# The first super-batch of the attention stage prepared tile by tile, with other PSUM banks in step 0

### What does this kernel compute?

```python
x = x + 0.5 * ffn(layernorm(x))                 # x: 16 x 256 x 128
# attention, 16 heads of 64, on a = layernorm(x)
q = einsum('bsd,hdk->bhsk', a, w_q)
k = einsum('bsd,hdk->bhsk', a, w_k)
v = einsum('bsd,hdk->bhsk', a, w_v)
z = einsum('bhqm,bhmk->bhqk', softmax(q k^T / 8), v)
x = x + (a + concat_heads(z) @ w_o)
x = x + 0.5 * ffn(layernorm(x))
```

### What does the change do?

For super-batch 0 alone: each ya tile signals its transpose, ahead of c_mul and c_add; tiles 0 and 1 are transposed to SC11, tiles 2 and 3 to SC10, and each half is rounded and subtracted by itself. Nine short matmuls that compute nothing are added on TensorE, five ahead of the transposes and four behind them. V of tiles 0 and 1 goes to the banks PT0 and PT1. In step 0, q and k of step 1 go to the banks Z and PJ without waiting for exps; their copies on ScalarE stand between the exps of the two sequences, and their subtractions on VectorE between the two inverse sums.

```diff
@@ -37,6 +37,7 @@
 
 ROW_RES, ROW_ID, ROW_WT, ROW = D, 2 * D, 2 * D + 1, 2 * D + 2
 
+WAIT_YA, WAIT_YT = 5, 4
 WAIT_X, WAIT_ROWS, WAIT_X1, WAIT_NORM = 5, (11, 8), 10, 3
 NOTOK = 2 * NT * P
 
@@ -207,6 +208,7 @@
         o_part, oT_ready, o_back_ps, o_added = sem("o_part"), sem("oT_ready"), sem("o_back_ps"), sem("o_added")
         z_lo, wo_in, wo_hi, wo_lo = sem("z_lo"), sem("wo_in"), sem("wo_hi"), sem("wo_lo")
         table_loaded = sem("table_loaded")
+        first_ya, first_yT, first_hi, first_lo = [sem(f"first_{k}") for k in ("ya", "yT", "hi", "lo")]
 
         block = ctx.enter_context(nc.Block())
 
@@ -487,11 +489,22 @@
 
 
 
-        QPS, KPS = SC[0]
         VPS = SC[1][0]
         MB = SC[1][1]
         LOGITS = MB[:, 0:BT * NE].rearrange("p (n e) -> p n e", e=NE)
         RANKS = MB[:, 0:(BT + 1) * NE].rearrange("p (n e) -> p n e", e=NE)
+
+        FIRST_YT = [SC[1][1], SC[1][0]]
+
+        def q_bank(b, s):
+
+            return Z if b == 0 and s == 1 else SC[0][0]
+
+        def k_bank(b, s):
+            return PJ if b == 0 and s == 1 else SC[0][1]
+
+        def v_bank(b, u):
+            return PT[u] if b == 0 and u < 2 else VPS
 
         def valid(b):
             return not isinstance(b, int) or 0 <= b < NSB
@@ -701,7 +714,7 @@
                 act_expert(act, E)
 
             def prep_hi(b, par):
-                act.wait_ge(yT_ps, b + 1)
+                act.wait_ge(yT_ps, b)
                 nc.scalar.activation(yTh[par][:], MB[:], ACT.Copy).then_inc(yT_hi, 1)
 
             def q_copy(b, s):
@@ -709,14 +722,14 @@
                 act.wait_ge(q_ps, k + 1)
                 if not is_step0(b, s):
                     act.wait_ge(scores_ps, 4 * k)
-                nc.scalar.activation(qTh[:], QPS[:], ACT.Copy).then_inc(q_hi, 1)
+                nc.scalar.activation(qTh[:], q_bank(b, s)[:], ACT.Copy).then_inc(q_hi, 1)
 
             def k_copy(b, s):
                 k = step_of(b, s)
                 act.wait_ge(k_ps, k + 1)
                 if not is_step0(b, s):
                     act.wait_ge(scores_ps, 4 * k)
-                nc.scalar.activation(kTh[:], KPS[:], ACT.Copy).then_inc(k_hi, 1)
+                nc.scalar.activation(kTh[:], k_bank(b, s)[:], ACT.Copy).then_inc(k_hi, 1)
 
             def exps(b, u, h):
                 g = at(b, u)
@@ -749,7 +762,7 @@
             def v_copy(b, u):
                 act.wait_ge(v_ps, step_of(b, u) + 1)
                 half = slice((u // BT) * TOK, (u // BT + 1) * TOK)
-                nc.scalar.activation(V[u % BT][:, half], VPS[:], ACT.Copy).then_inc(v_ready, 1)
+                nc.scalar.activation(V[u % BT][:, half], v_bank(b, u)[:], ACT.Copy).then_inc(v_ready, 1)
 
             def x_plus_y(b, par, tiles):
                 if not is_first(b, 2):
@@ -771,7 +784,10 @@
                         for i in range(2):
                             for h in range(2):
                                 exps(b, 2 * s + i, h)
-                    if valid(nb):
+                            if is_step0(b, s) and i == 0:
+                                q_copy(0, 1)
+                                k_copy(0, 1)
+                    if valid(nb) and not is_step0(b, s):
                         q_copy(nb, ns)
                         k_copy(nb, ns)
                     if valid(tb):
@@ -798,7 +814,9 @@
                     if s in (6, 7) and valid(b - 1):
                         residual(1, b - 1, x2, range(2 * s - 12, 2 * s - 10))
             load_exp_table(2)
-            prep_hi(0, 0)
+            for h, bank in enumerate(FIRST_YT):
+                act.wait_ge(first_yT, h + 1)
+                nc.scalar.activation(yTh[0][:, h * SEQ:(h + 1) * SEQ], bank[:, 0:SEQ], ACT.Copy).then_inc(first_hi, 1)
             q_copy(0, 0)
             k_copy(0, 0)
             v_copy(0, 0)
@@ -876,14 +894,16 @@
                 nc.vector.scalar_tensor_tensor(c_add[:], c_rs[:], -1.0, c_mv[:, :, 0], ALU.mult, ALU.mult) \
                     .then_inc(c_aff, 1)
                 if not is_first(b):
-                    dve.wait_ge(yT_ps, b)
+                    dve.wait_ge(first_yT, 2)
+                    if b > 1:
+                        dve.wait_ge(yT_ps, b - 1)
                 for j in range(BT):
                     ins = nc.vector.tensor_scalar(ya[:, j, :], x1[par][:, j, :], c_mv[:, j, 0:1],
                                                   c_rs[:, j:j + 1], ALU.subtract, ALU.mult)
                 ins.then_inc(ya_ready, 1)
 
             def prep_lo(b, par):
-                dve.wait_ge(yT_hi, b + 1)
+                dve.wait_ge(yT_hi, b)
                 nc.vector.tensor_tensor(yTl[par][:], MB[:], yTh[par][:].bitcast(F32),
                                         ALU.subtract).then_inc(yT_lo, 1)
 
@@ -892,12 +912,12 @@
                 dve.wait_ge(q_hi, k + 1)
                 if not is_step0(b, s):
                     dve.wait_ge(scores_ps, 4 * k)
-                nc.vector.tensor_tensor(qTl[:], QPS[:], qTh[:].bitcast(F32), ALU.subtract).then_inc(q_lo, 1)
+                nc.vector.tensor_tensor(qTl[:], q_bank(b, s)[:], qTh[:].bitcast(F32), ALU.subtract).then_inc(q_lo, 1)
 
             def k_low(b, s):
                 k = step_of(b, s)
                 dve.wait_ge(k_hi, k + 1)
-                nc.vector.tensor_tensor(kTl[:], KPS[:], kTh[:].bitcast(F32), ALU.subtract).then_inc(k_lo, 1)
+                nc.vector.tensor_tensor(kTl[:], k_bank(b, s)[:], kTh[:].bitcast(F32), ALU.subtract).then_inc(k_lo, 1)
 
             def maxima(b, u):
                 for h in range(2):
@@ -963,12 +983,16 @@
                         route_weight(dve, 1, b - 1)
                     if valid(b):
                         inverse_sums(b, 2 * s)
+                    if is_step0(b, s):
+                        q_low(0, 1)
+                        k_low(0, 1)
+                    if valid(b):
                         inverse_sums(b, 2 * s + 1)
-                    if valid(nb):
+                    if valid(nb) and not is_step0(b, s):
                         q_low(nb, ns)
                     if valid(tb):
                         probT_odd(tb, 2 * ts)
-                    if valid(nb):
+                    if valid(nb) and not is_step0(b, s):
                         k_low(nb, ns)
                     if valid(zb):
                         z_low(zb, zs)
@@ -985,8 +1009,18 @@
             prep_stats(0, 0)
             dve.wait_ge(c_stats, 1)
             prep_var(0)
-            prep_norm(0, 0)
-            prep_lo(0, 0)
+            dve.wait_ge(c_rstd, 1)
+            for j in range(BT):
+                ins = nc.vector.tensor_scalar(ya[:, j, :], x1[0][:, j, :], c_mv[:, j, 0:1], c_rs[:, j:j + 1],
+                                              ALU.subtract, ALU.mult).then_inc(first_ya, 1)
+            nc.vector.tensor_scalar(c_mul[:], c_rs[:], 1.0, None, ALU.add).then_inc(c_aff, 1)
+            nc.vector.scalar_tensor_tensor(c_add[:], c_rs[:], -1.0, c_mv[:, :, 0], ALU.mult, ALU.mult) \
+                .then_inc(c_aff, 1)
+            for h, bank in enumerate(FIRST_YT):
+                dve.wait_ge(first_hi, h + 1)
+                half = slice(h * SEQ, (h + 1) * SEQ)
+                nc.vector.tensor_tensor(yTl[0][:, half], bank[:, 0:SEQ], yTh[0][:, half].bitcast(F32),
+                                        ALU.subtract).then_inc([first_lo, yT_lo][h], 1)
             q_low(0, 0)
             k_low(0, 0)
             run(dve, batch)
@@ -1062,7 +1096,7 @@
                 left.clear()
 
             def pe_yT(b):
-                pe.wait_ge(ya_ready, b + 1)
+                pe.wait_ge(ya_ready, b)
                 for j in range(BT):
                     ins = nc.tensor.transpose(MB[:, j * P:(j + 1) * P], ya[:, j, :], ident[:])
                 ins.then_inc(yT_ps, 1)
@@ -1076,10 +1110,10 @@
                 return nc.tensor.matmul(o[:], hi[:, pair], yTl[par][:], start=False, stop=True)
 
             def pe_q(b, s, par):
-                pe_project(b, s, par, QPS, wqh, wql).then_inc(q_ps, 1)
+                pe_project(b, s, par, q_bank(b, s), wqh, wql).then_inc(q_ps, 1)
 
             def pe_k(b, s, par):
-                pe_project(b, s, par, KPS, wkh, wkl).then_inc(k_ps, 1)
+                pe_project(b, s, par, k_bank(b, s), wkh, wkl).then_inc(k_ps, 1)
 
             def pe_scores(i):
                 keys = slice(i * SEQ, (i + 1) * SEQ)
@@ -1107,12 +1141,12 @@
                                 prob[u % 4][:, h, c, j * P:(j + 1) * P], ident[:])
                     ins.then_inc(pT_ps, 1)
 
-            def pe_v(u, par):
+            def pe_v(u, par, bank=VPS):
                 half = slice((u // BT) * TOK, (u // BT + 1) * TOK)
                 t = slice((u % BT) * P, (u % BT + 1) * P)
-                nc.tensor.matmul(VPS[:], yTh[par][:, t], wvh[:, half], start=True, stop=False)
-                nc.tensor.matmul(VPS[:], yTh[par][:, t], wvl[:, half], start=False, stop=False)
-                nc.tensor.matmul(VPS[:], yTl[par][:, t], wvh[:, half], start=False, stop=True).then_inc(v_ps, 1)
```

(30 more changed lines are left out.)

### What does the profiler show before the change?

One profiled execution on the slowest core, in us unless ns is written; L12 is line 12 of the kernel. 1 busy time (PEld: TensorE's weight loads), 2 busy tenths in 40 slices (PEclk: granted clock), 3 DMA queues, 4 the chain that ended last, 5 costly groups with the idle time before them and its releaser, 6 DMA issues.

```text
span 746.3 us, 15933 instructions
## 1 busy us (share of the span) xinstructions
PE 681.7 (91%) x5450; PEld 534.4 (72%) x5450; DVE 525.4 (70%) x1416; ACT 526.0 (70%) x1598; POOL 372.4 (50%) x253
## 2 busy tenths in 40 slices
PE   5881986899999999999999999999999999996793
PEld 3840964777777877777777777777877877774493
DVE  6871524777788788788878787887788786873351
ACT  2660323888888888888888898788888888881231
POOL 4676441544454464647445654645474455543243
PEclk9575999899999999999999999999999999999797
DMA  9972250000000010010001000100000000000230
GB/s 253 336 224 66 68 160 25 14 2 15 1 2 1 2 58 2 1 30 31 1 2 45 8 1 1 39 1 1 16 10 1 1 18 5 1 2 18 75 86 25
DMA packets 37662, 30.76 MB, mean 41 GB/s; under 512 B 4138, under 2 KB 34557, under 8 KB 37584
## 3 DMA queue, kind: packets, MB, share of 16 engines
q1 hardware_dynamic: 32192, 23.14, 10.7%
q0 software_dynamic: 4096, 5.94, 2.3%
q10 hardware_dynamic: 1296, 0.69, 0.3%
HBM read 15.40 MB, written 18.97 MB: 46 GB/s over the span
## 4 chain that ended last, share of the span: by engine, by line
PE 78%; POOL 5%; DVE 5%; issue 5%; DMA 4%; ACT 2%; POOLq 0%; DVEq 0%; SPq 0%; ACTq 0%
PE Z L1127 16%; PE PT L1105 15%; PE SC L1091 13%; PE SC L1074 6%; PE SC L1075 4%; PE SC L1076 4%; POOL disp L352 3%; PE PJ L1138 2%; PE SC L1113 2%; PE PJ L1140 2%; PE PJ L1139 2%; PE SC L1115 2%; PE SC L1114 2%; PE PJ L413 1%; ACT shared L729 1%
## 5 line engine op out<-in xcount | busy, mean ns | idle before, releaser
L621 POOL TENSOR_TENSOR shared<-shared,rsum 128x1024 f32<-128x1024 f32 x128 | 239.9, 1895 | 213.8 <-DVE rsum L914 213.7
L729 ACT ACTIVATE shared<-SC,nbias 128x256 f32<-128x256 f32 x512 | 235.0, 482 | 67.1 <-DVE nbias L905 67.1
L905 DVE TENSOR_REDUCE nbias<-SC 128x2 f32<-128x512 f32 x256 | 160.3, 684 | 10.6 <-PE SC L1091 8.5
L1105 PEld LDWEIGHTS PT<-ident,shared 128*128 128x128 f32 x1024 | 119.2, 141 | 21.0 <-issue 5.6
L1105 PE MATMUL PT<-ident,shared 128*128 128x128 f32 x1024 | 133.8, 274 | 0.0
L729 ACT ACTIVATION_READ_ACCUMULATOR shared<-SC,nbias 128x1 f32 x512 | 109.3, 213 | 0.0
L921 DVE COPY X<-PT 128x512 f32<-128x512 f32 x128 | 87.4, 683 | 7.5 <-PE PT L1105 7.5
L739 ACT ACTIVATE X<-PT 128x512 f32<-128x512 f32 x128 | 82.0, 641 | 15.1 <-PE PT L1105 15.1
L1091 PE MATMUL SC<-kTh,qTh 64*128 64x256 f32 x512 | 79.4, 306 | 2.2 <-DVE kTl L900 2.0
L914 DVE RECIPROCAL rsum<-sums 128x4 f32<-128x4 f32 x128 | 22.7, 177 | 72.8 <-ACT shared L729 72.8
L1091 PE MATMUL SC<-kTh,qTl 64*128 64x256 f32 x512 | 72.7, 280 | 0.0
(11 more groups left out here) (163 smaller groups left out, 1391.7 us busy)
## 6 DMA issues: line engine op xcount, KB each, us to landing
disp<-empty SPq DMA_DIRECT2D x8, 516.0 KB, 7.1
wqk<-disp SPq DMA_DIRECT2D x12, 258.0 KB, 2.8
X<-in_x_dram SPq DMA_DIRECT2D x4, 512.0 KB, 7.4
ewo<-in_wo_dram SPq DMA_DIRECT2D x8, 256.0 KB, 6.8
x_dram<-shared SPq DMA_DIRECT2D x4, 512.0 KB, 5.6
X<-in_wi_dram SPq DMA_DIRECT2D x8, 256.0 KB, 6.1
shared<-x_dram SPq DMA_DIRECT2D x8, 256.0 KB, 2.9
out_dram<-r_row SPq DMA_DIRECT2D x8, 256.0 KB, 2.3
```

The source lines that it names most:

```text
L621: nc.gpsimd.tensor_tensor(v, v, bc(rsum[q][:], SEQ), ALU.mult).then_inc(prob_ready, 1)
L729: ins = nc.scalar.activation(prob[u % 4][:, h, c, :], SC[u % 2][h][:, c * SEQ:(c + 1) * SEQ], ACT.Exp, bias=nbias[u % 4][:, k:k + 1], accu ...
L905: nc.vector.tensor_reduce(nbias[u % 4][:, 2 * h:2 * h + 2], SC[u % 2][h][:].rearrange("p (c k) -> p c k", c=2), AX.X, ALU.max, negate=True ...
L1105: ins = nc.tensor.transpose(PT[h][:, j * SEQ + c * P:j * SEQ + (c + 1) * P], prob[u % 4][:, h, c, j * P:(j + 1) * P], ident[:])
```

### What were the times without the change?

| | us |
|---|---|
| median of 3 runs | 749.81 (749.25 to 750.61) |
| the profiled execution | 748.07, span 746.3 |
| PE busy | 681.7 (91% of the span) |
| DVE, ACT busy | 525.4, 526.0 (70% each) |
| POOL busy | 372.4 (50%) |
| one exp, L729 (ACT, 128x256) | 0.482, of 512 |

### What was expected?

It took the serial start of attention on an otherwise empty machine as the bound, with PE binding the pipeline from 151 us on; four terms summed to 4.2 us, taken as 4.0, giving 745.8 us, range 744.0 to 748.2.

### Faster or slower?

The kernel now needs 1.0% less time.

| | us |
|---|---|
| before, median of 4 runs | 749.53 (749.07 to 750.61) |
| after, median of 4 runs | 741.51 (741.01 to 743.76) |
| ratio | 0.9897, 95% interval 0.9874 to 0.992 |
| the profiled execution after | 741.65, span 739.8 |

The kernel is 7.7 us faster by the ratio, between 6.0 and 9.4 us by its interval. The two profiled executions differ by 6.5 us of span, less than the medians do.

What follows compares the result with a forecast made beforehand.

Steps and rivals of the forecast that it cites:

- the four places where the time would come from: Start of attention: ya and transposes 1.1 us, second V's bank wait 1.1, projection clock about 1.2, step 0 0.8.
- their shift: Pipeline from 151 us on, bound by PE: whatever the first steps gain should shift all that follows and the end.
- The transposes and halves: Ahead of the first projection: ya not waiting for c_mul and c_add, work in overlapping halves; 1.1 us back.
- The bank of V: Before the first scores: the second V's wait for the first V's bank goes; 1.1 us.
- The clock of the projections: First projections, at clock 0.58: short matmuls and earlier transposes keep the clock, k and kTl come about 1.2 us earlier.
- Step 0: Between its exps and step 1's scores: copies move between exps, subtractions under the second four; 2.06 less 1.2 leaves 0.8 us.
- the clock of steps 1 and 2: Possible spoiler: PE idles in one piece between k of step 1 and the next V; costs up to 6.7 us.
- what the prediction feared: Two steps of 8 us at clock 0.58: up to 6.7 us lost, 752.5 us; slower by over 0.2%: chance 0.03.

Runs made afterwards that it cites:

- the later six against seventeen: The changed kernel with no edit, six later executions, against 17 others of the kernel before (median 748.15 us): 742.48 us, ratio 0.9928.

### Why was the prediction wrong in size?

The prediction was 745.8 us, 4.0 us under the kernel before, with 744.0 as the lowest likely time. Measured were 741.5 us against 749.5, and in a second measurement of the same two kernels 742.5 against 748.2. The direction and the four places where the time would come from were right; the size was too small. Two steps of the prediction failed. It priced the clock only for the first projections, at 1.2 us, where holding it was worth 2.2 us; and it put all that lies behind the first steps at nothing but their shift, where the pair of medians holds 3.2 us more than the 4.8 us of the changed stretch.

**The main cause of the gain.** The serial head of the attention stage is 4.81 us shorter, from the start of c_rs (the last instruction of the preparation that the change leaves as it was) to the scores of step 2 (26.49 us before, 21.68 after, and 21.67 in a second trace), and the pipeline behind it, in which PE is busy 8.00 of 8.00 us, carries that unchanged to its end. The largest part is TensorE's clock, which the short matmuls keep at 1.00 through the preparation: the first projections ran at a granted clock of 0.58 before and of 1.00 after. With the nine short matmuls taken out of the changed kernel the stretch is 2.20 us longer; with short matmuls alone added to the kernel before, sized so that they delay nothing, it is 2.19 us shorter. Each number is of one trace, and they come from opposite directions.

**The transposes and halves** were put at 1.1 us. The first projection starts 0.86 us earlier after c_rs, and with the short matmuls left out it still does (0.85), so this is the order of the work alone. The step was right and a little too large.

**The bank of V** was put at 1.1 us, the 1.18 us between the end of kTl and the scores of before. With V sent through one bank again the changed kernel's first scores came 0.74 us later, and those of step 2 0.80 us. The 1.18 us held some of the low clock (the kernel before with short matmuls alone had 0.91 us there) and 0.15 us that stay after the change.

**The clock of the projections** was put at 1.2 us, for q and k alone, and this is the term that was mis-sized. With short matmuls alone the kernel before had kTl 1.26 us earlier, as the term said, but the scores stood behind the V matmuls too, which had run at the low clock in part. To the first scores it measured 1.37 us (changed kernel without short matmuls) and 1.46 us (kernel before with them); 0.7 to 0.8 us more came in the two steps behind, which the sum left out. The 0.43 us of a matmul at a granted clock of 0.50 and the 0.23 us at 1.00 are the two levels, 1.2 and 2.4 GHz. The Trainium skill, in "TensorE: Matmul & The Clock Gate", section "Wait — 56ns, not 53.3ns?", gives 426.7 ns and 215.7 ns for back-to-back matmuls of 512 columns at these levels; the trace agrees with the first, and its 0.23 us is a little over the second.

**Step 0** was put at 0.8 us. It measured 1.04 us: with its old order alone put back it lasted 7.52 us instead of 6.48. In that kernel step 1 lost 0.63 us as well, at a granted clock of 0.62.

**What the sum had no term for** is step 1. Before, it ran at a mean clock of 0.62, 9.07 us long; after, at 1.00, 8.45 us. The prediction named the clock of steps 1 and 2 only as the way in which the change could fail, by a longer idle time in one piece. That idle time came: PE waited 2.28 us for the exps before the third V. The clock stayed at 1.00 all the same. A window of before over step 1 would have shown the other side, that the low clock was there already. It also bears on what the prediction feared, 6.7 us for two steps of 8 us at 0.58: step 1 at 0.62 was only 0.6 us longer than at 1.00, since PE waits for exps in it (busy 6.16 of 8.45 us after the change). What keeps the clock of step 1 is not shown. In the changed kernel it fell with either part taken away (9.04 us at 0.84 without the short matmuls, 9.08 us at 0.62 with the old order of step 0), but the kernel before with seven and four short matmuls kept it at 1.00 with the old order. The parts taken one at a time (0.86, 2.20, 1.66 and 0.80 us) add up to 5.5, which is more than 4.81, since the 0.6 us of step 1 are in two of them.

**The rest of the measured 8.0 us is not in the stretch that was changed.** The eight rank matmuls at the end of the attention stage took 1.86 us in the trace of before, at a granted clock of 0.50, and 1.04 us after, at 1.00. But the two kernels that were the one before with short matmuls had 1.04 us too, as had the changed kernel without them; the changed kernel with step 0's old order had 1.86 (at 0.50), that with one bank for V 1.30 (at 0.74), and the changed kernel itself had 1.21 (at 0.80) in its second trace. So the length goes with the clock at that moment and not with any one part of the edit; I would not book it as a gain. And c_rs itself, ahead of which all eight traces do the same work, started anywhere from 114.11 to 116.40 us in eight traces. The profiled pair differed by 6.5 us of span, 0.59 of it ahead of the change. Counted from c_rs to the end of the span the changed kernel took 625.7 and 625.1 us in its two traces and the kernel before 631.6 in its one, 5.9 to 6.5 us more. That the four runs' medians differed by 8.0 us, and the later six against seventeen by 5.7, lies within their intervals, 6.0 to 9.4 and 3.5 to 7.3 us. The second measurement's 5.7 us lie inside the range that was predicted, which reached 5.8 us under the kernel before; the first one's 8.0 do not, and 1.5 us of these stand in no trace, since the profiled pair differed by 6.5. I estimate the change to be worth about 6 us: 4.8 shown in the stretch, and a little over 1 behind it, of which the rank matmuls are a part and the rest has no shown cause.

**What stays open** is why the clock falls in step 1 in some kernels and not in others. The kernel before with seven and four short matmuls and the one with fourteen and nine do the same work in the same order from the first scores on, and PE was busy 4.57 of 7.60 us and 4.58 of 7.60 us in step 0; in step 1 the first had a clock of 1.00 and 8.34 us, the second 0.64 and 9.43 us. The amount of idle time alone doesn't decide it. Each of these is one trace, so no run shows how often either kernel does which.

### What carries over to other kernels?

Where a pipeline bound by one engine starts behind a serial head, a microsecond of the head is a microsecond of the kernel, and the banks that later stages will need are free at that time. Before pricing such a head, read the granted clock of every stretch up to the first one that is steady: each under 1.00 is a term of the sum, and a small one where the engine waits for others as well (0.6 us for the 9 us of step 1). Short matmuls that fill a wait pay only if they end before what PE waits for; time one first (0.235 us here), since fourteen and nine instead of seven and four turned a gain of 2.8 us into none. And compare traces from a mark that the change doesn't touch.

### What was not expected of the hardware?

- A single short call, 128 by 128 by 128 in f32, came as two matmul records and took 0.235 us at a granted clock of 1.00.
- With the same order of work and the same busy time in step 0, step 1 ran once at clock 1.00 and once at 0.64. The Trainium skill, in "TensorE: Matmul & The Clock Gate", section "Part 1: The HAM clock gate (the "warmup" mystery)", says that the number of matmuls at the low level differs from run to run of one kernel; the two traces of the changed kernel agree, with 1.04 and 1.21 us for the same eight rank matmuls at granted clocks of 1.00 and 0.80, and no run here shows the reason.
- The same work ahead of the change ended 2.3 us apart in eight traces (c_rs from 114.11 to 116.40 us), which is more than any single part of the change was worth.
